# Adding the first mixture's rows during attention, a reordered loop body, and normalising on ScalarE

**Trace summary.** The page is one execution under the profiler, slowest core; times in us unless marked ns, Lnnn a source line. Parts: engine busy times, 40 slices in busy tenths (PEclk is TensorE's granted clock), DMA queues, the critical chain, the costliest instruction groups (busy, mean ns, idle before and its releaser), DMA issues.

```text
span 1647.7 us, 33493 instructions
## 1 busy us (share of the span) xinstructions
PE 1403.1 (85%) x9970; PEld 1065.8 (65%) x9970; DVE 1040.0 (63%) x2961; ACT 890.7 (54%) x1551; POOL 592.1 (36%) x1101
## 2 busy tenths in 40 slices
PE   5999999299953679999999999999999998659990
PEld 4788777299952346666666666666666665459990
DVE  4666688422235547778887888887888877532224
ACT  4656656155532336666666666666666656425550
POOL 2443155545532222224422342424332422225551
PEclk9999999599985779999999999999999999879995
DMA  8500001277743111110111011110111000047765
GB/s 283 229 1 1 1 27 39 73 221 227 228 134 115 33 49 49 49 46 16 54 48 54 22 38 48 54 45 16 53 49 54 23 8 24 7 143 222 227 206 155
DMA packets 94846, 138.79 MB, mean 84 GB/s; under 512 B 13956, under 2 KB 71820, under 8 KB 92707
## 3 DMA queue, kind: packets, MB, share of 16 engines
q1 hardware_dynamic: 84050, 120.27, 23.4%
q0 software_dynamic: 9088, 16.88, 2.9%
q10 hardware_dynamic: 1616, 0.53, 0.1%
HBM read 88.66 MB, written 50.79 MB: 85 GB/s over the span
## 4 chain that ended last, share of the span: by engine, by line
PE 70%; DVE 12%; issue 5%; DMA 5%; ACT 3%; POOL 2%; SPq 1%; DVEq 1%; ACTq 0%; POOLq 0%
PE banks L1207 11%; PE banks L1247 10%; PE banks L1232 9%; PE banks L706 8%; PE banks L716 8%; PE banks L271 3%; PE banks L272 3%; DVE m_rec L1533 2%; PE banks L1254 2%; PE banks L1213 2%; DVE m_own L1533 2%; DVE x L871 2%; DMA shared<-mixed 2%; PE banks L1272 1%; POOL sorted L494 1%
## 5 line engine op out<-in xcount | busy, mean ns | idle before, releaser
L1359 ACT ACTIVATE work<-banks 128x1024 f32<-128x1024 f32 x384 | 383.7, 1025 | 131.9 <-PE banks L1232 130.4
L1533 DVE TENSOR_REDUCE m_rec<-banks 128x2 fp32r<-128x512 f32 x512 | 334.8, 684 | 65.7 <-PE banks L1207 65.3
L1500 POOL TENSOR_SCALAR parts<-shared,headmask 96x256 fp32r<-96x256 f32 x256 | 117.6, 474 | 367.0 <-DMA shared<-draft_k 259.0
L745 ACT ACTIVATE work<-banks,work 128x256 f32<-128x256 f32 x312 | 148.0, 474 | 183.2 <-PE banks L706 183.1
L1207 PE MATMUL banks<-wide,q_rec 96*128 96x512 f32 x512 | 226.7, 455 | 5.4 <-DVE m_rec L1533 5.0
L676 POOL DMA_INDIRECT mixed<-shared,row_index x156 | 153.3, 983 | 167.1 <-DVE shared L846 135.1
L716 PEld LDWEIGHTS banks<-work 128*128 128x128 f32 x1248 | 187.2, 191 | 15.7
L1533 DVE TENSOR_REDUCE m_own<-banks 128x2 fp32r<-128x512 f32 x256 | 167.0, 685 | 39.3 <-PE banks L1207 39.2
L1232 PE MATMUL banks<-q_rec,wide 128*128 128x256 f32 x1024 | 180.5, 299 | 10.4 <-ACT w_raw L1385 5.1
L706 PE MATMUL banks<-xn,work 128*128 128x256 f32 x624 | 188.4, 387 | 0.0
L716 PE MATMUL banks<-work 128*128 128x128 f32 x1248 | 188.2, 274 | 0.0
(11 more groups left out here) (290 smaller groups left out, 2385.8 us busy)
## 6 DMA issues: line engine op xcount, KB each, us to landing
work<-in_experts SPq DMA_DIRECT2D x78, 578.0 KB, 4.0
sorted<-shared SPq DMA_DIRECT2D x16, 1032.0 KB, 16.9
xb<-sorted SPq DMA_DIRECT2D x78, 129.0 KB
shared<-mixed SPq DMA_DIRECT2D x16, 512.0 KB, 3.9
shared<-draft_k SPq DMA_DIRECT2D x48, 128.0 KB, 2.6
shared<-draft_q SPq DMA_DIRECT2D x48, 128.0 KB, 2.6
shared<-draft_rq SPq DMA_DIRECT2D x48, 128.0 KB, 2.6
draft_k<-splits SPq DMA_DIRECT2D x16, 256.0 KB, 2.0
```

The lines of the kernel that those rows point to most:

```text
L745: nc.scalar.activation(b.h[:, n % 2, m, :], bank[:, m, 0:SLOTS], ACT.Gelu, bias=b.wb[:, n % DEPTH, 1024 + m:1025 + m]).then_inc(s["z_gelu" ...
L1359: nc.scalar.activation(b.p[:, k.slot("unit", P_SLOTS), :].rearrange("p (a n) -> p a n", a=2), bank[:, st:st + 2, :], ACT.Exp, scale=SCALE) ...
L1500: ins = nc.gpsimd.tensor_scalar(b.k_own[0:QK, 4 * g + h, :], b.k_parts[:, g, 0:SEQ], b.headmask[0:QK, h:h + 1], 1.0, ALU.mult, ALU.mult)
L1533: nc.vector.reduce_max(cols[:, t, at:at + 2 * step:step], src.rearrange("p (a n) -> p a n", a=2), AX.X).then_inc(s["s_free"], 1)
```

**Timings so far.**

- median of 3 runs: 1646.55 us (1644.17 to 1646.8)
- the profiled execution's own time: 1649.55 us
- its span: 1647.7 us
- busy: PE, DVE, ACT, POOL: 1403.1, 1040.0, 890.7, 592.1 us (85%, 63%, 54%, 36%)
- last chain by engine: PE 70%, DVE 12%, issue 5%, DMA 5%, ACT 3%, POOL 2%
- mean granted TensorE clock: 0.932 of full speed

**Reference program.**

```python
x = x + 0.5 * _L0_ffn_ref(layernorm(x))           # x: 16 entries x 256 rows x 128 columns
x = x + _L0_attn_ref(layernorm(x))                # linear attention
x = x + 0.5 * _L0_ffn_ref(layernorm(x))
x = x + 0.5 * _L1_ffn_ref(layernorm(x))           # first mixture: the 2 best of 8 experts for each row
x = x + _L1_attn_ref(layernorm(x))                # attention, 16 heads of 8 columns
x = x + 0.5 * _L1_ffn_ref(layernorm(x))           # last mixture, same weights

def _L1_attn_ref(hidden_states, past_states, ...):
    attn = softmax(q @ k.T * SCALE)                         # own keys, 256
    output = merge(attn @ v) @ Wo + bo
    rq = output @ Wrq + brq
    rk, rv = past_states @ Wrk + brk, past_states @ Wrv + brv   # 2 pasts of 256, the same for all entries
    rattn = softmax(rq @ rk.T * SCALE)
    recursive_output = merge(rattn @ rv).mean(axis=0)
    gate = sigmoid(concat(output, recursive_output) @ Wg + bg)
    return output * (1 - gate) + recursive_output * gate
```

**Modification.** VectorE adds the first mixture's chunks as events of attention's order: chunk 0 ahead of the first entry, chunks 1 and 2 in the prologue, 3 to 6 in the first walk, 7 in the second. Each chunk gets statistics of its own, bn_stats and bn_aggr on VectorE and eight small operations on GpSimd, and ScalarE normalises the entries with a scale and a bias. The past keys are projected and drafted ahead of the first entry's, and are placed by ScalarE, with the constant rows below them, in the second walk; before, VectorE did so in the prologue and at the end of the first walk. `yl` has eight buffers, in the tile that later holds the past keys, and reading back no longer waits for earlier chunks. The tables of the full body have other places for most events. Declarations and signatures are left out of the diff.

```diff
+FIRST_BACK = 3
...
-    for c in range(NCH):
-        if c > 1:
-            sp.wait_ge(*s.at("x_added", c - 1))
-        sp.dma_start(b.yl[:, c % 2, :, :], back[c]).then_inc(s[f"back_{c % 2}"], 16)
+    for c in range(NCH if s.turn == 1 else FIRST_BACK):
+        sp.dma_start(b.yl[:, c, :, :], back[c]).then_inc(s[f"back_{c}"], 16)
...
-        if stats:
-            v.wait_ge(*s.at("x_added", c + 1))
-            for j in range(CT):
-                t = c * CT + j
-                nc.vector.bn_stats(b.bn[:, t, :], b.x[:, t, :]).then_inc(b.bn_done, 1)
...
+    for c in range(NCH if s.turn == 1 else 0):
+        combine(v, nc, b, s, c)
+
+
+def combine(v, nc, b, s, c):
+
+    v.wait_ge(*s.at(f"back_{c}", 16))
+    for k in range(2):
+        if k == 1:
+            v.wait_ge(*s.at("mixed", CT * (c + 1)))
+        for j in range(CT):
+            t = c * CT + j
+            ins = nc.vector.scalar_tensor_tensor(b.x[:, t, :], b.yl[:, c, j, C * k:C * k + C],
+                                                 b.rt[:, 2 + k, t:t + 1], b.x[:, t, :], ALU.mult, ALU.add)
+            if k == 0:
+                ins.then_inc(s["mixed"], 1)
+    ins.then_inc(s["x_added"], 1)
...
-    "own_max": ((93, 110, 115, 205), (693, 720, 735, 805), (1293, 1375, 1390, 1460), (1893, 1920, 1935, 2005)),
-    "rec_max": ((305, 320, 330, 405, 505, 520, 530, 605), (905, 927, 935, 1005, 1105, 1120, 1130, 1205), (1493, 1520, 1535, 1605, 1705, 1708, 1730, 1805), (2105, 2120, 2135, 2205, 2305, 2320, 2330, 2335)),
-    "own_turn": (325, 930, 1530, 2130),
-    "rec_turn": (730, 1330, 1930, 2360),
-    "save": (340, 590, 745, 955, 1150, 1340, 1555, 1740, 1940, 2165, 2345, 2375),
-    "pv": (310, 510, 710, 910, 1110, 1310, 1510, 1710, 1903, 2110, 2310, 2355),
-    "flip": (105, 525, 780, 1025, 1125, 1380, 1625, 1725, 1980, 2225, 2325, 2425),
-    "place": (940, 1540, 2150, 2460)}
+    "own_max": ((81, 110, 127, 162), (756, 820, 835, 862), (1225, 1368, 1390, 1417), (1831, 1920, 1990, 2062)),
+    "rec_max": ((273, 320, 378, 443, 468, 527, 530, 605), (905, 927, 928, 1048, 1105, 1120, 1123, 1225), (1493, 1520, 1533, 1631, 1686, 1701, 1711, 1798), (2105, 2120, 2128, 2243, 2305, 2320, 2330, 2335)),
+    "own_turn": (311, 923, 1523, 2123),
+    "rec_turn": (718, 1343, 1930, 2360),
+    "save": (335, 542, 745, 950, 1139, 1316, 1642, 1794, 1940, 2153, 2327, 2363),
+    "pv": (310, 522, 722, 922, 1122, 1310, 1510, 1722, 1903, 2117, 2322, 2355),
+    "flip": (13, 582, 780, 945, 1237, 1368, 1570, 1830, 1968, 2127, 2352, 2438),
+    "place": (651, 1515, 2223, 2380)}
 ONCE_AT = {
-    ("norm", "x", 0): 10,
-    ("mid", "out", 0): 120,
-    ("fin", "ctx", 0): 125,
-    ("prep", "x", 0): 335,
-    ("fin", "gate", 0): 210,
-    ("mid", "rq", 0): 335,
+    ("norm", "x", 0): 255,
+    ("mid", "out", 0): 138,
+    ("fin", "ctx", 0): 173,
+    ("prep", "x", 0): 395,
+    ("fin", "gate", 0): 242,
+    ("mid", "rq", 0): 198,
     ("fin", "mix", 0): 610,
     ("prep", "k", 0): 615,
-    ("prep", "q", 0): 740,
-    ("fin", "mix", 1): 1135,
-    ("route", "stat", 0): 1140,
-    ("keep", "out", 0): 1145,
-    ("route", "turn", 0): 1735,
-    ("route", "logits", 0): 1810,
-    ("route", "pick", 0): 1815,
-    ("route", "mark", 0): 1820,
-    ("route", "rank", 0): 2085,
-    ("route", "send", 0): 2090,
-    ("own", "ctx", 0): 2352,
-    ("prep", "v", 0): 2350,
-    ("route", "sent", 0): 2352}
+    ("prep", "q", 0): 648,
+    ("fin", "mix", 1): 1197,
+    ("route", "stat", 0): 1268,
+    ("keep", "out", 0): 1355,
+    ("route", "turn", 0): 1565,
+    ("route", "logits", 0): 1702,
+    ("route", "pick", 0): 1720,
+    ("route", "mark", 0): 1769,
+    ("route", "rank", 0): 1917,
+    ("route", "send", 0): 1977,
+    ("own", "ctx", 0): 2359,
+    ("prep", "v", 0): 2331,
+    ("route", "sent", 0): 2396}
...
+    if own and not mid:
+        for g in range(NG):
+            side[g, 1] += [("comb", "x", 3 + g, 0, 0), ("stat", "x", 3 + g, 0, 0)]
+    elif own and not rec:
+        side[0, 0] += [("comb", "x", 3 + NG, 0, 0), ("stat", "x", 3 + NG, 0, 0)]
+        for g, at in enumerate(((1, 1), (2, 0), (2, 1), (3, 0))):
+            side[at] += [("place", "past", g, 0, 0)]
...
-    events = [("prep", kind, 0, 0, 0) for kind in ("x", "k", "q")]
-    events += [("past", "k", 0, 0, 0), ("prep", "v", 0, 0, 0), ("past", "v", 0, 0, 0)]
+    events = [("comb", "x", 0, 0, 0), ("stat", "x", 0, 0, 0), ("norm", "first", 0, 0, 0), ("past", "k", 0, 0, 0)]
+    events += [("prep", kind, 0, 0, 0) for kind in ("x", "k", "q")]
+    events += [("back", "x", c, 0, 0) for c in range(FIRST_BACK, NCH)]
+    events += [("comb", "x", 1, 0, 0), ("prep", "v", 0, 0, 0), ("past", "v", 0, 0, 0)]
+    events += [("comb", "x", 2, 0, 0)]
+    events += [("stat", "x", c, 0, 0) for c in (1, 2)]
     events += [("place", kind, g, 0, 0) for g in range(NG) for kind in ("k", "q")]
     events += maxima("next", 0) + [("turn", "next", 0, 0, 0)]
-    events += [("place", "past", g, 0, 0) for g in range(NG)]
...
-                pe.wait_ge(s["sel_own"] if kind == "own" else s["sel_rec"], 1)
+                pe.wait_ge(*((s["sel_own"], 1) if kind == "own" else (s["sel_rec"], NG)))
...
+    def xn(entry):
+        for j in range(BT):
+            tile = bass.ds(entry * BT + j, 1)
+            ins = nc.scalar.activation(b.xn[:, j, :], b.x[:, tile, :], ACT.Identity, bias=b.ln[:, 0, tile],
+                                       scale=b.ln[:, 4, tile])
+        ins.then_inc(s["xn_ready"], 1)
+
+    def place_past(g):
+        heads = slice(4 * g, 4 * g + 4)
+        if g == 0:
+            act.wait_ge(s["staged_past"], STAGE_DMAS * 16)
+            act.wait_ge(moe["x_added"], NCH)
+        nc.scalar.copy(b.k_rec[QK:P, heads, :].rearrange("p h (a n) -> p (h a) n", a=PAST),
+                       b.sel[QK:P, NH + 4 * PAST * g:NH + 4 * PAST * (g + 1), None].to_broadcast([32, 4 * PAST, SEQ])
+                       ).then_inc(s["sel_rec"], 1)
+        for h in range(4):
+            ins = nc.scalar.activation(b.k_rec[0:QK, 4 * g + h, :], b.past_parts[:, g, :], ACT.Copy,
+                                       scale=b.headmask[0:QK, h:h + 1])
+        ins.then_inc(s["placed_past"], 1)
+
     def body(what, kind, g, u, t, e):
-        if what in ("max", "pv", "flip", "keep", "norm", "place", "route"):
+        if what == "place" and kind == "past":
+            place_past(g)
+            return
+        if what in ("max", "pv", "flip", "keep", "place", "route", "comb", "stat", "back"):
+            return
+        if what == "norm" and kind == "first":
+            act.wait_ge(s["a_stat"], STATS_OPS)
+            xn(0)
+            return
+        if what == "norm":
+            if not k.rec:
+                act.wait_ge(s["a_stat"], STATS_OPS * ((e + 1) // 2 + 1))
+            elif not k.fin:
+                act.wait_ge(s["a_stat"], STATS_OPS * NCH)
+            xn(e + 1)
...
-            if k.n.get("unit", 0) == P_SLOTS - 2:
-                act.wait_ge(s["placed_past"], NG)
...
+        if what == "back":
+            back = b.mixed.rearrange("(c j p k) f -> c p j (k f)", c=NCH, j=CT, p=P)
+            sp.dma_start(b.yl[:, g, :, :], back[g]).then_inc(moe[f"back_{g}"], 16)
+            return
...
+    def stat(c):
+        n = STATS_OPS * c
+        done = s["a_stat"]
+        tiles = slice(CT * c, CT * c + CT)
+        shift, whole, minus, t, r = (b.ln[:, k, tiles] for k in range(5))
+        pool.wait_ge(s["a_mv"], CT * c + CT)
+        nc.gpsimd.tensor_scalar(whole, b.mv[:, tiles, 1], LN_EPS, None, ALU.add).then_inc(done, 1)
+        nc.gpsimd.tensor_scalar(minus, b.mv[:, tiles, 0], -1.0, None, ALU.mult).then_inc(done, 1)
+        pool.wait_ge(done, n + 2)
+        nc.gpsimd.tensor_tensor(r, whole, b.half_power[:, 0:CT], ALU.pow).then_inc(done, 1)
+        pool.wait_ge(done, n + 3)
+        nc.gpsimd.tensor_tensor(t, r, r, ALU.mult).then_inc(done, 1)
+        pool.wait_ge(done, n + 4)
+        nc.gpsimd.tensor_tensor(t, t, whole, ALU.mult).then_inc(done, 1)
+        pool.wait_ge(done, n + 5)
+        nc.gpsimd.tensor_scalar(t, t, -0.5, 1.5, ALU.mult, ALU.add).then_inc(done, 1)
+        pool.wait_ge(done, n + 6)
+        nc.gpsimd.tensor_tensor(r, r, t, ALU.mult).then_inc(done, 1)
+        pool.wait_ge(done, n + 7)
+        nc.gpsimd.tensor_tensor(shift, minus, r, ALU.mult).then_inc(done, 1)
...
-        elif what == "norm":
-            xn(e + 1)
-        elif what == "place" and kind == "past":
-            if g == 0:
-                v.wait_ge(s["staged_past"], STAGE_DMAS * 16)
-            for h in range(4):
-                ins = nc.vector.tensor_scalar(b.k_rec[0:QK, 4 * g + h, :], b.past_parts[:, g, :],
-                                              b.headmask[0:QK, h:h + 1], None, ALU.mult)
-            ins.then_inc(s["placed_past"], 1)
-        elif what == "own" and kind == "ctx" and not k.mid:
-
-            nc.vector.tensor_copy(b.k_rec[QK:P, :, :].rearrange("p h (a n) -> p (h a) n", a=PAST),
```

(70 more changed lines are left out.)

**Predicted.** Where the change acts first, VectorE alone was taken to bound the kernel, 28.5 us on the chain of waits. Savings of 26 (start) + 7 (loop) + 3 (end) = 36 us took 1646.5 to 1611 us, range 1592 to 1632.

**Effect.** New time over old: 0.973, so faster.

The changed kernel takes 1599.78 us (median of 4 runs, 1597.07 to 1601.52), beside 1645.92 us before on the same chip: a ratio of 0.973, 95% interval 0.9713 to 0.9747, or 46 us less. The profiled spans are 1647.7 and 1599.2 us, 48.5 us apart, and this difference can be laid out stage by stage. The marks are starts that both timelines show: VectorE's first addition of the first mixture, the first normalising of attention, ScalarE's exponentials (8 in each of the first two walks, 24 in the third and in each body), and the last mixture's last row tile but one.

The account below looks back on a forecast made before the run.

Parts of the forecast that it names:

- the loop saves 0.6 us per body, 7 us in all: Twelve loop bodies, 53.8 us each: the new order recovers some of VectorE's normalising and TensorE's waits, 7 us in all.
- 2.0 us of VectorE's normalising per body: Loop body: VectorE loses 2.0 us of normalising (20.7 us over 10.4 bodies), which ScalarE has room for.
- 1.5 us of TensorE's wait for maxima: Loop body: TensorE waited 16.1 us for VectorE's maxima ahead of the own scores, 1.5 us per body, partly recoverable.
- the first entry can be normalised 9 us after the first addition, 19 us saved: Start of attention: one chunk added, its statistics and normalising take 9 us instead of 28.5, about 19 us off.
- the draft of the past keys, put ahead, leaves the line, 4 us saved: Start of attention: past keys' draft (3.35 us) and issue run during the chunk's statistics, roughly 4 us off the line.
- of 11 us of placing taken off VectorE, 8 are given back in the first two walks: First two entries: VectorE loses 6.42 and 4.42 us; ScalarE's placing and four additions give back 8 of 11, 3 saved.
- the end saves 3 us: Last mixture: eight buffers instead of two let reads run ahead and output stores start sooner, 3 us.
- 26 us forecast at the start: Start of attention, summed: 19 + 4 + 3 = 26 us saved.

**Why the prediction was right, and where it was not.**

The total was forecast at 1611 us and is 1599.8, inside the range of 1592 to 1632 and on the right side. That is partly luck. The sum behind it put most of the gain at the start of attention and little in the loop, and the runs show the reverse. The stages below are read from one trace of each kernel.

The main cause of the measured 46 us is the body of attention's loop, run twelve times: 53.20 us before and 50.51 after, 32.3 us in twelve bodies of the spans' difference of 48.5. Of the 2.7 us per body, 1.2 came in the old kernel from moving the normalising alone, on the same VectorE, from the head of the body to a later place. At the head it ran into GpSimd's placing of keys and queries: in the old kernel's trace the one body in which GpSimd had nothing to place there took 51.92 us, and the eleven others took 52.63 to 54.37. In three of the eleven TensorE's granted clock also fell to its lower level for a stretch behind the wait, which is about 0.3 of the 1.2 us (an estimate from 1.26 us in each of the three); the changed kernel's loop has no such fall. The rest of the 2.7 came from the new places of the other events: with ScalarE normalising and the old places the body took 52.08 us. With all new places and VectorE normalising it took 50.49, so at the new place it makes no difference which engine normalises.

**Step: the loop saves 0.6 us per body, 7 us in all.** This term failed; it measured 2.7 and 32.3 us. The prediction read 2.0 us of VectorE's normalising per body as work to take away, and 1.5 us of TensorE's wait for maxima as something of which some comes back. (Of the 16.1 us that it gives to this wait, the row has 15.0 for the maxima.) It did not ask why two normalisings took 1.9 us there and 0.59 us at the start of attention. In eleven of the twelve bodies GpSimd was placing keys and queries at that moment, and VectorE was held, in nine of them until GpSimd's last cast was over and in two until the cast before it. The Trainium skill, page "SBUF — State Buffer", section "Who interferes with whom", says that a VectorE instruction in a 2-port perf mode contends with GpSimd, that whoever issues first has the shared ports for its whole instruction, and that the other is blocked. The trace agrees in that the blocked instruction took up to 1.69 us instead of 0.34. It differs in that the hold outlasted the GpSimd instruction in progress and went on over those that came behind it; which perf mode VectorE's instruction ran in no run here shows. The hold at the head made the own maxima late, and TensorE stood 1.28 us per body (15.3 us in twelve). Beyond this, waits of 0.2 to 0.4 us each, for the recursive maxima, a projected row, the routing and others, went as well: TensorE's listed waits fell from 34.3 to 6.7 us over the loop, and its time without any matmul from 37.2 us (638.40 less 601.21 busy) to 10.6 (606.14 less 595.58). That is 26.6 of the 32.3 us; of the other 5.6 about 4 are the three bodies with the fallen clock, in which TensorE was busy for 51.1 us each instead of 49.8.

**Step: the first entry can be normalised 9 us after the first addition, 19 us saved.** Right, and somewhat better: 6.9 us, 21.6 saved. The eight small operations on GpSimd took 3.1 us.

**Step: the draft of the past keys, put ahead, leaves the line, 4 us saved.** This failed: the prologue became 4.5 us longer. The prediction had the past keys' split run while the chunk's statistics were taken. ScalarE does its events in order, and the split stood behind the first normalising; its draft (2.61 us) and three issues then came right ahead of the first entry's keys, whose own draft took 4.73 us instead of 2.01. With the projection moved ahead of the first chunk it did leave the chain, and the first exponential came only 1.7 us sooner: the additions of chunks 1 and 2 and their statistics on GpSimd, which the prediction put at nothing, then stood ahead of the first placing.

**Step: of 11 us of placing taken off VectorE, 8 are given back in the first two walks (the passes over entries ahead of the loop).** Mis-sized: they gave back all of it and 9.5 us more. The first walk lost 6.42 us of placing and gained four additions with their statistics of about 3.6 us each, and 14.7 us of these stood in the chain; it came out 0.7 us longer, less than the spread of 38.0 to 40.2 us over the six kernels that share its code. The second walk gained 8.8 us. ScalarE's idle time was read as room, but in that walk it is ScalarE that makes each exponential, and the 17.8 us of placing stand in the chain between exponentials: the four steps in which ScalarE places took 24.3 us together, and the same four before 14.2. In the six kernels in which ScalarE places the pasts this walk took 50.2 to 53.3 us, in the two in which VectorE does 41.7 and 42.5. No run takes the placing out of this walk by itself. The six also add a chunk there, and TensorE's granted clock in the walk was 0.64 in the changed kernel and 0.79 before, so how much of the 8.8 us each of these has stays open.

**Step: the end saves 3 us.** Mis-sized: 7.9 us. The mechanism was as told, but two buffers had cost a wait for the reading back at six of the eight chunks, 5.5 us together, which the prediction did not read from the trace. The additions with their waits became about 6 us shorter; the other 1.9 us, ahead of them and behind the last one, were not looked into.

So two errors met: 26 us forecast at the start were 9.9 by the stages (21.6 + 2.3 less 4.5, 0.7 and 8.8), or 7.6 without the 2.3 us that are not the change's; 7 us in the loop were 32.3. That they nearly cancelled is luck. What is left open is which single events of the order make up the 1.5 us that are not the collision. With ScalarE normalising, new places in the first half of the body alone brought 0.8 us, in the second half alone none, and only both together 1.6.

**What to carry to other kernels.**

Where an instruction takes several times as long in one place as in another, look at what the other engines do at that moment before counting it as load: moving it can bring as much as giving it to another engine. In a pipeline with one list of events for all engines, an engine's idle share says little about room; ask between which two links of the chain the new work will stand, as with the placing on ScalarE between exponentials. And when a stage's start is brought forward, follow the next engine in its own order: work meant to run meanwhile may be queued behind the very thing that it should overlap.

**What the runs showed of the hardware that was not expected.**

- Two fp32 normalisings of 128x128 from SBUF to SBUF on VectorE took 0.59 to 0.64 us where GpSimd was idle or the place was clear of it, and 1.65 to 1.94 us while GpSimd ran a series of three or four multiplies and two casts of 96x256. The hold lasted beyond the multiply in progress: in nine of eleven bodies to the last cast of the series (in the body shown, from 877.34 to about 878.94 us), in the other two to the cast before it.
- VectorE's additions with two SBUF inputs slowed much less beside the same placing on GpSimd: eight of them took 3.11 us at 538.75 us in the changed kernel, and 2.30 us elsewhere.
- ScalarE took 0.64 us to scale 96x512 fp32 (2.56 us for four), VectorE 0.40 us (6.42 us for sixteen).
